# Attention in a decoder layer: one more step between scores, turned probabilities and values, and another order of the side work

## What was changed

Turned probabilities come two steps after the scores and values three, so everything behind them moves by one step: the turn and copy of the inverse sums from step 4 (mod 3) to 5, the normalisation from 5 to 6, the split of y from 6 to 7, the output projection from 4 and 5 to 5 and 6. The normalisation now stands ahead of the row maximum in VectorE's step. The second pair (k tiles) is projected at step 4 instead of 6 and rounded at 7 instead of 9. The factor 1/sqrt(32) is put on q (and on its bias, once) where the projected tile leaves PSUM, instead of in the exponential; the row maximum comes out negated from the reduction itself, without the small second operation. The stores of the middle rows are issued after the first two stackings and ahead of the third.

```diff
--- before.py
+++ after.py
@@ -145,7 +145,7 @@
         k_stack = [sb(f"k_stack{i}", [P, NHEAD, T], F32R) for i in range(2)]
         v_rows = [sb(f"v_rows{i}", [P, NT, NHEAD, HD]) for i in range(2)]
 
-        row_max, neg_max = sb("row_max", [P, 2, 4]), sb("neg_max", [P, 12, 4])
+        neg_max = sb("neg_max", [P, 12, 4])
         row_sum, inv_sum = sb("row_sum", [P, NT, NHEAD]), sb("inv_sum", [P, NT, NHEAD])
         probs = sb("probs", [P, 2, 512])
         probsT = sb("probsT", [P, 2, 512])
@@ -176,7 +176,7 @@
         yt_hi_done, yt_lo_done = sem("yt_hi_done"), sem("yt_lo_done")
         wo_done, res_biased, x_mid_done = sem("wo_done"), sem("res_biased"), sem("x_mid_done")
 
-        scores_done, max_done, neg_done, exp_done = sem("scores_done"), sem("max_done"), sem("neg_done"), sem("exp_done")
+        bias_scaled, scores_done, neg_done, exp_done = sem("bias_scaled"), sem("scores_done"), sem("neg_done"), sem("exp_done")
         pt_done, pt_out, pv_done = sem("pt_done"), sem("pt_out"), sem("pv_done")
         ones_built, inv_done, inv_spread, inv_turned, inv_out, y_normed = sem("ones_built"), sem("inv_done"), sem("inv_spread"), sem("inv_turned"), sem("inv_out"), sem("y_normed")
 
@@ -199,9 +199,9 @@
         taps_lo = r_lo[0:CH].rearrange("p a b -> p (a b)")[:, 0:TAPW]
 
         QK_TILES = ((0, 1), (4, 5), (2, 3), (6, 7))
-        QK_AT = (3, 6, 7, 9)
-        AFTER_QK = (4, 7, 8, 10)
-        ROTATED = (6, 9, 10)
+        QK_AT = (3, 4, 7, 9)
+        AFTER_QK = (4, 5, 8, 10)
+        ROTATED = (6, 7, 10)
 
         def group_at(s, first, b2, b3):
 
@@ -248,14 +248,16 @@
                     sp.dma_start(x_in[:], x[row].rearrange("(t p) c -> p t c", p=P)).then_inc(x_loaded, 16)
                 if b2:
                     stack_up(b2, 3)
+                if b1:
+                    ge(sp, scores_done, b1.n * 12 - 12)
+                    stack_up(b1, 0)
+                    stack_up(b1, 1)
                 if b3:
                     for t in range(NT):
                         sp.wait_ge(x_mid_done, b3.n * 2 + (t + 1))
                         sp.dma_start(xm[t * P:(t + 1) * P, row3, :], x_res[:, t, :]).then_inc(x_mid_stored, 16)
                 if b1:
-                    ge(sp, scores_done, b1.n * 12 - 12)
-                    for i in range(3):
-                        stack_up(b1, i)
+                    stack_up(b1, 2)
 
             schedule(sp, body)
             sp.wait_ge(x_mid_stored, 32 * B)
@@ -336,7 +338,9 @@
                 dst, src = weight_dst(wT_hi, woT_hi, psum, w)
                 act.activation(dst, src, ACT.Copy).then_inc(w_hi_done, 1)
             act.wait_ge(const_loaded, 16 * CONST_LOADS)
+            act.activation(bias_qk[:, 0:KT], bias_qk[:, 0:KT], ACT.Copy, scale=SCALE).then_inc(bias_scaled, 1)
             act.wait_ge(taps_stored, 32)
+            act.wait_ge(bias_scaled, 1)
 
             def exps(b, u):
                 g, qt, heads, nk = unit(u)
@@ -347,7 +351,7 @@
                 for j, r in enumerate(heads):
                     cols = slice(j * nk, (j + 1) * nk)
                     ins = act.activation(probs[:, u % 2, cols], s_bank[u % 2][:, cols], ACT.Exp,
-                                         bias=neg_max[:, u, j:j + 1], scale=SCALE,
+                                         bias=neg_max[:, u, j:j + 1],
                                          accum_out=row_sum[:, qt, 4 * g + r:4 * g + r + 1])
                 ins.then_inc(exp_done, 1)
 
@@ -395,7 +399,7 @@
                         ge(act, r_lo_done, b1.n * 4 + (i - 1))
                         for m, tile in enumerate(QK_TILES[i]):
                             ins = act.activation(q_rot[:, i % 2, m, :], bank[:, m * T:(m + 1) * T], ACT.Identity,
-                                                 bias=bias_qk[:, tile:tile + 1])
+                                                 bias=bias_qk[:, tile:tile + 1], scale=SCALE if tile < KT else 1.0)
                         ins.then_inc(qk_out, 1)
                     if s in (3, 11) and b1:
                         t = (3, 11).index(s)
@@ -403,14 +407,14 @@
                         if t == 0:
                             ge(act, pv_done, b1.n * 12 - 12)
                         act.activation(v_rows[b1.parity][:, t], bank[:].rearrange("p (h d) -> p h d", d=HD), ACT.Copy).then_inc(v_out, 1)
-                    if s == 0 and b3:
-                        probs_out(b3, 11)
-                    if s >= 1 and b2:
-                        probs_out(b2, s - 1)
-                    now = group_at(s, 4, b2, b3)
+                    if s < 2 and b3:
+                        probs_out(b3, s + 10)
+                    if s >= 2 and b2:
+                        probs_out(b2, s - 2)
+                    now = group_at(s, 5, b2, b3)
                     if now:
                         inv_copy(*now)
-                    now = group_at(s, 6, b2, b3)
+                    now = group_at(s, 7, b2, b3)
                     if now:
                         y_high(*now)
                     if b2:
@@ -458,10 +462,8 @@
                 g, qt, heads, nk = unit(u)
                 nh = len(heads)
                 dve.wait_ge(scores_done, b.n * 12 + (u + 1))
-                dve.tensor_reduce(row_max[:, u % 2, 0:nh], s_bank[u % 2][:].rearrange("p (h k) -> p h k", h=nh),
-                                  AX.X, ALU.max).then_inc(max_done, 1)
-                dve.wait_ge(max_done, b.n * 12 + (u + 1))
-                dve.tensor_scalar(neg_max[:, u, 0:nh], row_max[:, u % 2, 0:nh], -SCALE, None, ALU.mult).then_inc(neg_done, 1)
+                dve.tensor_reduce(neg_max[:, u, 0:nh], s_bank[u % 2][:].rearrange("p (h k) -> p h k", h=nh),
+                                  AX.X, ALU.max, negate=True).then_inc(neg_done, 1)
 
             def invert(b, g):
                 dve.wait_ge(exp_done, b.n * 12 + (3 * g + 3))
@@ -486,16 +488,16 @@
 
             def body(b0, b1, b2, b3):
                 for s in range(12):
+                    now = group_at(s, 6, b2, b3)
+                    if now:
+                        normalise(*now)
                     if b2:
                         maxima(b2, s)
                     now = group_at(s, 3, b2, b3)
                     if now:
                         invert(*now)
-                    now = group_at(s, 5, b2, b3)
-                    if now:
-                        normalise(*now)
                     bank = g_bank[(s - 1) % 3]
-                    now = group_at(s, 6, b2, b3)
+                    now = group_at(s, 7, b2, b3)
                     if now:
                         y_low(*now)
                     if s in ROTATED and b1:
@@ -521,8 +523,8 @@
                         norm_stats(b0)
                     if s == 7 and b0:
                         norm_apply(b0)
-                    if s in (5, 6) and b3:
-                        t = s - 5
+                    if s in (6, 7) and b3:
+                        t = s - 6
                         dve.wait_ge(wo_done, b3.n * 2 + (t + 1))
                         dve.wait_ge(res_biased, b3.n + 1)
                         dve.tensor_tensor(x_res[:, t, :], g_bank[(s - 1) % 3][:], x_res[:, t, :], ALU.add).then_inc(x_mid_done, 1)
@@ -638,17 +640,17 @@
                 if s in QK_AT and b1:
                     i = QK_AT.index(s)
                     pe.wait_ge(xt_lo_done, b1.n * 2 + 2)
-                    if i in (1, 3):
-                        pe.wait_ge(qk_out, b1.n * 4 + (i + 1) // 2)
-                    if i == 2 and b3:
-                        pe.wait_ge(x_mid_done, b3.n * 2 + 1)
+                    if i == 2:
+                        pe.wait_ge(qk_out, b1.n * 4 + 2)
+                    if i == 3 and b3:
+                        pe.wait_ge(x_mid_done, b3.n * 2 + 2)
                     project_qk(b1, i, bank)
-                if s in (4, 5) and b3:
-                    t = s - 4
+                if s in (5, 6) and b3:
+                    t = s - 5
                     if b1:
-                        pe.wait_ge(v_out, b1.n * 2 + 1) if t else pe.wait_ge(xt_lo_done, b1.n * 2 + 2)
+                        pe.wait_ge(qk_out, b1.n * 4 + 1) if t else pe.wait_ge(v_out, b1.n * 2 + 1)
                     else:
-                        pe.wait_ge(v_out, 2 * B)
+                        pe.wait_ge(qk_out, 4 * B)
                         pe.wait_ge(x_mid_done, b3.n * 2)
                     pe.wait_ge(yt_lo_done, b3.n * 4 + 4)
                     project_rows((yT_hi, yT_lo), (woT_hi, woT_lo), slice(t * P, (t + 1) * P), slice(0, C), bank, wo_done)
@@ -657,18 +659,18 @@
                 for s in range(12):
                     if b2:
                         scores(b2, s)
-                    if s == 0 and b3:
-                        turn_probs(b3, 11)
-                    if s >= 1 and b2:
-                        turn_probs(b2, s - 1)
-                    now = group_at(s, 4, b2, b3)
+                    if s < 2 and b3:
+                        turn_probs(b3, s + 10)
+                    if s >= 2 and b2:
```

(10 more changed lines are left out.)

## The computation

```python
qkv = x @ Wqkv.T + bqkv
q, k, v = jnp.split(qkv, 3, axis=-1)
q, k, v = (to_heads(q), to_heads(k), to_heads(v))
q = _rope(q)
k = _rope(k)
scale = 1.0 / jnp.sqrt(jnp.float32(HD))
att = jnp.einsum('bhqd,bhkd->bhqk', q, k) * scale
att = jnp.where(causal, att, -jnp.inf)
att = jax.nn.softmax(att, axis=-1)
y = jnp.einsum('bhqk,bhkd->bhqd', att, v)
y = y.transpose(0, 2, 1, 3).reshape(b, t, c)
y = y @ Wo.T + bo
```

## The kernel as it stood

| | before |
|---|---|
| time, median of 3 runs | 2751.14 us (2747.89 to 2758.91) |
| the profiled execution's own time | 2750.25 us |
| its span | 2748.6 us |
| TensorE busy | 2520.4 us (92%), 14600 matmuls |
| VectorE busy | 1193.1 us (43%), 2201 instructions |
| ScalarE busy | 1147.1 us (42%), 2835 instructions |
| GpSimd busy | 751.9 us (27%), 707 instructions |
| granted TensorE clock, mean | 0.97 of full speed |

### Profiler output for the unedited kernel

The page is one execution under the profiler, slowest core; times in us unless marked ns, Lnnn a source line. Parts: engine busy times, 40 slices in busy tenths (PEclk is TensorE's granted clock), DMA queues, the critical chain, the costliest instruction groups (busy, mean ns, idle before and its releaser), DMA issues.

```text
span 2748.6 us, 42534 instructions
## 1 busy us (share of the span) xinstructions
PE 2520.4 (92%) x14600; PEld 2126.4 (77%) x14600; DVE 1193.1 (43%) x2201; ACT 1147.1 (42%) x2835; POOL 751.9 (27%) x707
## 2 busy tenths in 40 slices
PE   6989999999995788888699999999999999999998
PEld 5777777777774777777588888888888888888887
DVE  4656666666644888888431221212221222112221
ACT  3666566666655566665332222222222222222222
POOL 2333333433322888888000000000380000000000
PEclk8999999999988999999799999999999999999999
DMA  6456565565642344444440111011240111101100
GB/s 139 80 92 101 88 100 92 94 108 88 106 72 81 125 155 154 155 155 139 157 144 33 62 62 62 8 54 62 92 138 1 62 62 62 49 14 62 62 16 16
DMA packets 129939, 233.64 MB, mean 85 GB/s; under 512 B 12312, under 2 KB 20792, under 8 KB 129824
## 3 DMA queue, kind: packets, MB, share of 16 engines
q1 hardware_dynamic: 125104, 223.12, 33.2%
q0 software_dynamic: 2560, 8.39, 1.0%
q10 hardware_dynamic: 2160, 0.53, 0.1%
HBM read 131.18 MB, written 50.50 MB: 66 GB/s over the span
## 4 chain that ended last, share of the span: by engine, by line
PE 51%; DMA 0%; DVE 0%; ACT 0%; issue 0%; SPq 0%; DVEq 0%; ACTq 0%
PE moe_bank L742 17%; PE moe_bank L744 17%; PE moe_bank L743 17%; DMA w_stage<-in_w 0%; DVE w_lo L1374 0%; ACT L1318 0%; SPq L1241 0%; SPq L1245 0%; DVE x_rows L1405 0%; ACT w_hi L1304 0%; DVE h_lo L1388 0%; ACT hid L1318 0%; SPq L1233 0%; ACT h_hi L1322 0%; DVE tile_sum L1337 0%
## 5 line engine op out<-in xcount | busy, mean ns | idle before, releaser
L1388 DVE TENSOR_TENSOR h_lo<-hid,h_hi 128x512 fp32r<-128x512 f32 x256 | 182.7, 714 | 1077.9 <-ACT h_hi L1322 1077.9
L1318 ACT ACTIVATE hid<-moe_bank,b_cols 128x512 f32<-128x512 f32 x256 | 176.6, 690 | 1023.2 <-PE moe_bank L744 1023.2
L742 PE MATMUL moe_bank<-z_hi,w_hi 128*128 128x512 f32 x1024 | 399.4, 390 | 3.0 <-DVE w_lo L1374 3.0
L742 PE MATMUL moe_bank<-w_hi,h_hi 128*128 128x512 f32 x1024 | 398.5, 389 | 1.2 <-DVE h_lo L1388 1.2
L743 PE MATMUL moe_bank<-z_lo,w_hi 128*128 128x512 f32 x1024 | 399.3, 390 | 0.0
L744 PE MATMUL moe_bank<-z_hi,w_lo 128*128 128x512 f32 x1024 | 399.1, 390 | 0.0
L744 PE MATMUL moe_bank<-w_hi,h_lo 128*128 128x512 f32 x1024 | 398.4, 389 | 0.0
L743 PE MATMUL moe_bank<-w_lo,h_hi 128*128 128x512 f32 x1024 | 398.3, 389 | 0.0
L742 PE MATMUL conv_y<-kv_hi,taps_hi 128*128 128x320 f32 (+1 forms) x640 | 203.2, 318 | 79.1 <-DVE terms L997 56.8
L461 DVE TENSOR_REDUCE row_max<-attn_bank 128x2 f32<-128x512 f32 (+1 forms) x192 | 132.8, 691 | 271.8 <-PE attn_bank L564 146.2
L742 PEld LDWEIGHTS moe_bank<-z_hi,w_hi 128*128 128x128 f32 x1024 | 192.6, 188 | 43.1 <-issue 3.0
(11 more groups left out here) (180 smaller groups left out, 4884.0 us busy)
## 6 DMA issues: line engine op xcount, KB each, us to landing
q_stack<-r_hi SPq DMA_DIRECT2D x64, 256.0 KB, 7.0
k_stack<-r_hi SPq DMA_DIRECT2D x64, 256.0 KB, 5.8
z_hi<-zT_d SPq DMA_DIRECT2D x16, 1024.0 KB, 7.6
z_lo<-zT_d SPq DMA_DIRECT2D x16, 1024.0 KB, 9.7
x_rows<-x_d SPq DMA_DIRECT2D x16, 1024.0 KB, 8.5
x_in<-in_x SPq DMA_DIRECT2D x16, 512.0 KB, 4.5
q_stack<-r_lo SPq DMA_DIRECT2D x32, 256.0 KB, 8.1
k_stack<-r_lo SPq DMA_DIRECT2D x32, 256.0 KB, 8.0
```

Source lines behind the costliest of these rows:

```text
L742: pe.matmul(out, lhs[0], rhs[0], start=first, stop=False)
L1318: act.activation(hid[:, j % 2, :], h_bank[j % 4][:], ACT.Gelu_apprx_tanh, bias=b1_cols[:, e, j:j + 1]).then_inc(h_bank_free, 1)
L1388: dve.tensor_tensor(h_lo[:, j % 2, :], hid[:, j % 2, :], h_hi[:, j % 2, :].bitcast(F32), ALU.subtract).then_inc(h_low, 1)
```

## Measured

The kernel now needs 3.2% less time.

The kernel after takes 2665.14 us (median, 2662.92 to 2667.22) against 2752.01 us before in the same comparison: a ratio of 0.9682, 95% interval 0.9660 to 0.9703, 86.9 us less. The forecast was 2692 us with 2668 to 2718: the direction was right, but of the 87 us the forecast held 59.

The account below looks back on a forecast made before the run. The prediction took TensorE to bound the attention, the only stage changed. Its waits of 35.4, 21.3 and 11.1 us sum to 67.8; less 10 us kept, about 58 us off 2751 gives 2693; it predicted 2692 us, range 2668 to 2718.

Parts of the forecast that it names:

- the direction: Whole kernel: faster by over 0.5% at 0.93, within 0.5% at 0.04, slower at 0.03.
- TensorE sets the time of the attention: Attention stage, 450 to 550 us: TensorE busy 91.92 of 100 us, scalar and vector engine about 62 each.
- The lag covers the waits for normalised values and probabilities: Attention steps: later turning and normalisation meet TensorE's waits, 35.4 us in 34 for normalised values, 11.1 in 16 for probabilities.
- the place of the normalisation ahead of the maximum: VectorE's step: normalising ahead of the row maximum helps meet the 35.4 us of waits for normalised values.
- The stacking: Second pair, rounded at 7: stacking starts two steps earlier, not held behind middle rows' stores; meets 21.3 us in 15 waits.
- The sum: Attention: 67.8 us of TensorE waits less 10 us kept gives about 58 us, so 2751 - 58 = 2693 us.
- rise a little: Granted clock, 0.89 between 50 and 150 us and 0.98 later, may rise with fewer gaps; no size given.
- The border whose gaps the forecast read, at 503 us: Short steps around a batch's end: one wait of each of the three causes, 1.14, 1.08 and 0.93 us.
- The waits that stay: 10 us kept for waits in the first and last batches, which lack covering projections, and for new waits.
- the rival that it named: Steps 11, 0, 1: scalar engine limits, 5 us new waits in each of 16 batches, about 2765 us; slower 0.03.

## Looking back

### Why the prediction was right in direction and short by a third

**The main cause.** TensorE no longer stands idle at a batch's border, and with that its clock no longer falls there. In the attention, from 60 us on, TensorE's idle time went from 76.4 to 26.4 us and its busy time, for the same matmuls, from 719.6 to 685.8 us: 50.0 us of waits and 33.8 us of busy time, of which the clock is some 28 us, make the 83.8 us by which the convolution starts earlier. No part does it by itself. With the lag alone the kernel took 2737.5 us, with the order of the stores alone 2735.7 us (each 13 us less than before); with both 2715.5 us; with both and the second pair rounded at step 7, 2671.4 us; with the whole change 2665.1 us. With everything but the order of the stores it took 2734.9 us, with everything but the early rounding 2672.0 us.

**TensorE sets the time of the attention: right.** It was busy 92 of 100 us there before and 98 after (450 to 550 us), and the gain is all in that stage.

**The lag covers the waits for normalised values and probabilities: right.** The first fell from 35.4 us to 6.2 us with the lag alone and to 0.3 us in the kernel after; the wait to turn probabilities, 11.1 us before, is gone. It is mainly the steps that the lag moved them to that did it. The forecast named the place of the normalisation ahead of the maximum as a part of it: with that undone, 8.8 us of this wait came back, another wait fell by 6.3 us, and the time did not change (2665.3 us).

**The stacking: right that both its time and the stores matter, wrong on how.** The forecast said that the second pair, rounded two steps earlier, would by that no longer be held behind the stores of the middle rows. In the kernel before the stores did not hold it: its stacking was issued at 544.0 us, 12 us behind them. Rounding at step 9 in the kernel after cost only 7 us (2672.0 us), while the old order of the stores cost 70 us (2734.9 us). The lag and the early rounding make the order matter: the second piece of the middle rows is ready a step later, at step 7, and SyncE, which issues in order, waits for it with both stackings behind it; TensorE's waits for the stacking were then 42.7 us, 3.33 us at one border, and not the 21.3 us that the kernel before has. The Trainium skill, "DMA: Bandwidth & Descriptors", in its section on the anatomy of one DMA, says that a wait on a semaphore is done by the issuing sequencer, ahead of the dispatch. The trace agrees: the store's issues stretch over 7.74 us with one wait inside, and the next transfer is issued behind them. Rounding early and splitting early are two ways to the same end: with VectorE's old, longer list (the maximum in two operations, the normalisation behind it) rounding at 7 instead of 9 was worth some 42 to 44 us (2715.5 to 2671.4 us).

**The sum: the step that failed is the clock, which had no term in it.** The forecast counted 67.8 us of waits, took 10 us to stay, and let the clock "rise a little" without a number. Busy time fell by 33.8 us, and the clock is an estimated 27.5 us of that, from busy time and granted clock in windows of 5 us; where the other 6 us come from is not shown. The trace of before showed it, had the windows been cut finer than 100 us: behind 11 of the 15 borders between 100 and 800 us a window of 5 us shows a granted clock under 0.9, and at one of them (553 us) four transposes take 0.97 instead of 0.60 us. The border whose gaps the forecast read, at 503 us, is one of the other four. That the gaps cause this is shown by filling them: with 16 idle transposes at each border of the kernel before, and nothing moved to come earlier, the clock stayed at 1.00 from 150 to 800 us, TensorE's busy time without the added transposes fell by 27.8 us, and the kernel was 13.5 us faster (0.9949, 0.9933 to 0.9966), though it had 224 matmuls more. The runs of the kernel before say the same: from the fastest (2741 us) to the slowest (2757 us) of the 35 beside the experiments the mean granted clock goes from 0.975 to 0.964. The Trainium skill, "TensorE: Matmul & The Clock Gate", in its part on the clock gate, says that the array's clock is let through at 1.2 or 2.4 GHz by how busy the array has been of late. The trace agrees on the two levels (0.50 and 1.00 granted) and shows the fall after gaps of 1.14 and 1.10 us close together.

**The waits that stay: mis-sized the other way.** Of the idle time 50.0 us came back, not 58. The forecast kept 10 us, and the new wait for the split x alone is 15.2 us, 1.1 us in 14 passes. That is a weak form of the rival that it named, ScalarE as the limit in the three short steps 11, 0 and 1: in the kernel after ScalarE works without a gap from 502.1 to 509 us, over a batch's border, and the rounded y stands in its list behind exponentials and the rounded x. The lag also moved the split of y into the step of the first split of x, ahead of it, and VectorE stands idle for the rounded y for 1.82 us there; no run changed that order, so its share is not shown. The wait cost 1.1 us a pass and not 5.

**What stays open.** The new order of the stores with the early rounding or the shorter VectorE list, but without the lag, wasn't tried, so that the lag is needed is not shown by itself; that the order of the stores is needed, and that the lag, the order and the early rounding suffice but for 6 us, is. Why the clock falls behind some borders and not behind others with the same gaps is open too. The split into idle and busy time rests on one profile of each kernel.

### What to carry to other kernels

When an engine's step comes later, look at what its result releases on an engine that issues in order: here a store that became ready one step later held back two transfers whose data were there, and 70 of 87 us hung on the order of three lines. Price a gap on TensorE by the wait and by what runs behind it: cut the windows down to some microseconds and compare the time of one and the same matmul ahead of and behind the gap, at several borders, since one border can be an exception. And undo parts together as well as one by one, since two parts that cover for each other look needless when each is taken away alone: rounding the second pair late cost 7 us, and leaving out the smaller operations and the place of the normalisation 6 us, but all of these together 50 us.

### What the runs showed of the hardware that was not expected

Gaps of little over 1 us can be enough: after two of them (1.14 and 1.10 us, 0.4 us of work between) the granted clock went to 0.50, and four transposes took 0.97 us for 0.60. But the length of the gaps alone doesn't decide: at four borders of the same kernel such a pair (at 503 us 1.14 and 1.08 us) left it at 1.00, and with the lag and the new order of the stores it fell at every second of eight borders, though each has one gap of 2.07 to 2.09 us. Transposes of an identity alone, 16 in a border, kept it at 1.00 from 150 to 800 us. It also stayed at 1.00 where gaps of 0.5 to 0.6 us were left (the kernel after with rounding at step 9: 1.00 in each window from 100 to 650 us), and in the kernel after with its single gap of 1.1 us in a pass.
